# Rewriting the self-attention stage of a three-stage decoder layer

### What does this kernel compute?

```python
q, k, v = inputs @ WQ, inputs @ WK, inputs @ WV
score = (q @ k.T) / scale * band            # 100 x 100, the band multiplies
x = x + softmax(score) @ v                  # inputs = layernorm(x)

Q, K, V = (n @ W_Q.T + b_Q), (ctx @ W_K.T + b_K), (ctx @ W_V.T + b_V)   # n = layernorm(x), 16 heads of 64
scores = where(attn_mask, -10000.0, Q @ K.T / 8)
x = x + (softmax(scores) @ V) @ W_out.T + b_out

logits = xf @ Wg                            # xf = layernorm(x), top 2 of 16
for e in range(16):
    h = silu(xf @ W1[e] + b1[e]) * (xf @ W11[e] + b11[e])
    y = y + (h @ W2[e] + b2[e]) * gates[:, e]
x = x + y + silu(xf @ Ws1 + bs1) * (xf @ Ws11 + bs11) @ Ws2 + bs2
```

### Which lines change?

- Weights and biases of the cross-attention are loaded with two heads per 128 partitions in contiguous rows; the biases come as rows and are transposed on TensorE, in place of a load of single elements. The products with the biases become 16 products with a widened tile.
- In the self-attention the query and key weights are multiplied with each other first, so that one product over x replaces two. The layer norms use the statistics operation (bn_stats, bn_aggr) and one activation per batch. The sums of the softmax come from the activation that takes the exponential.
- The folding of the weights, and the transposes and splits of the first batch's context, are put in the order of TensorE, ScalarE and VectorE between the steps of the attention. GpSimd splits A and that context.
- This stage computes the queries of batches 0 and 1 only and leaves them in SBUF. The other 14 batches are computed inside the cross-attention, in groups of 4, 4, 4 and 2, the first group in the periods of batches 0 and 1.
- In the cross-attention the queries of a batch are loaded at 0.89 of the period before, not at 0.02. The mask is copied to DRAM one batch at a time, not all 16 at the start.

```diff
+QGROUPS = [(2, 4), (6, 4), (10, 4), (14, 2)]
+QCOLS = 4 * S
...
-Q_AT = (0.594, 0.647, 0.734, 0.787, 0.894, 0.947)
-Q_TURNS = (6, 5, 5, 0)
+Q_AT = {9: (0.110, 0.180, 0.240, 0.594, 0.647, 0.734, 0.787, 0.894, 0.947),
+        7: (0.110, 0.180, 0.240, 0.594, 0.647, 0.734, 0.787), 4: (0.594, 0.647, 0.734, 0.787)}
+Q_TURNS = [(0, 9), (0, 7)] + [(group, 4) for group in (1, 2, 3) for _ in range(4)]
...
+    out = [(-1.0, "n2", 0, 0), (-0.9, "copy", 1, 0)]
...
+        if b + 2 < NB:
+            out.append((period_at(first, b, 0.30), "copy", b + 2, 0))
         if b + 1 < NB:
-            out.append((first[b] + 0.02 * length, "q", b + 1, 0))
-            out.append((first[b] + 0.04 * length, "nat", b + 1, 0))
-        if b % GB == GB - 1 and b // GB + 2 < NGRP:
-            out.append((first[b] + 0.06 * length, "n2", b // GB + 2, 0))
+            if b:
+                out.append((period_at(first, b, 0.89), "q", b + 1, 0))
+            out.append((period_at(first, b, 0.04), "nat", b + 1, 0))
...
+SIDE = (["turn_w", "bias", "square"] + [f"v{c}" for c in range(NC)] + ["uw", "A0", "A1", "uwT", "A2", "A3",
+        "wo0", "wo1", "ctx0", "const", "ctx1"] + [f"q{h}" for h in range(4)] + ["ctx2"]
+        + [f"q{h}" for h in range(4, 8)] + ["VO0"] + [f"q{h}" for h in range(8, 12)] + ["VO1"]
+        + [f"q{h}" for h in range(12, 16)] + ["VO2", "VO3"])
+AT = {name: n for n, name in enumerate(SIDE)}
...
+                for n, b in enumerate((b_Q, b_K, b_V)):
+                    sp.dma_start(b_rows[n * H // 2:(n + 1) * H // 2, :], b.rearrange("(t p) -> t p", p=128))\
+                        .then_inc(b_in, 16)
+                sp.wait_ge(const_filled, NAT)
                 load_ctx(sp, nat, ctx_in[0], nat_in)
...
-                for t, w in ((wQ, W_Q), (wK, W_K)):
-                    act.dma_start(t[:, :, :], w.rearrange("(h j) d -> j h d", j=DK)).then_inc(wqk_in, 16)
-                for t, w in ((bQ, b_Q), (bK, b_K)):
-                    act.dma_start(t[:, :], w.rearrange("(h j) -> j h", j=DK), allow_slow_non_contiguous=True).then_inc(wqk_in, 16)
-                act.dma_start(wo[:, :], W_out).then_inc(wv_in, 16)
-                act.dma_start(wV[:, :, :], W_V.rearrange("(h j) d -> j h d", j=DK)).then_inc(wv_in, 16)
-                act.dma_start(bV[:, :], b_V.rearrange("(h j) -> j h", j=DK), allow_slow_non_contiguous=True).then_inc(wv_in, 16)
-                act.dma_start(bo[:, :], b_out.rearrange("(a d) -> a d", a=1)).then_inc(wv_in, 16)
...
+                for t, w in ((wsq, wq_s), (wsk, wk_s)):
+                    act.dma_start(t[:, :], w).then_inc(wsqk_in, 16)
+                act.dma_start(wsv[:, :], wv_s).then_inc(wsv_in, 16)
+                for t, w in ((wQ[:, :, :], W_Q), (wK[:, :, 0:D], W_K)):
+                    act.dma_start(t, w.rearrange("(t p) d -> p t d", p=128)).then_inc(wQK_in, 16)
+                act.dma_start(wo[:, :], W_out).then_inc(wo_in, 16)
+                act.dma_start(wV[:, :, :], W_V.rearrange("(t p) d -> p t d", p=128)).then_inc(wo_in, 16)
+                act.dma_start(bo[:, :], b_out.rearrange("(a d) -> a d", a=1)).then_inc(wo_in, 16)
...
+                def exp(c):
+                    act.wait_ge(s_least, c + 1)
+                    for b in range(c * CB, (c + 1) * CB):
+                        act.activation(pr[:, b, :], pr[:, b, :], ACT.Exp, bias=least[:, b:b + 1], scale=-1.0,
+                                       accum_out=rsum[:, b:b + 1]).then_inc(s_exp, 1)
...
+                copy_v(3)
+                copy_side("uw", uwT[:, :], side("uw", H, 2 * D + 1)).then_inc(done("uw"), 1)
+                copy_A(0)
+                exp(0)
+                copy_A(1)
+                exp(1)
+                copy_pT(0)
+                exp(2)
+                copy_pT(1)
+                copy_A(2)
+                exp(3)
+                copy_pT(2)
+                copy_A(3)
+                copy_pT(3)
+                for n in range(2):
+                    copy_side(f"wo{n}", woT[:, 4 * n:4 * n + 4, :], side(f"wo{n}", a=4)).then_inc(done(f"wo{n}"), 1)
+                root(0, NC)
+                normalise(0, NC)
+                root(1, NC + 1)
+                upper_ctx(0)
+                normalise(1, NC + 1)
+                upper_n2(0)
+                root(2, NC + 2)
+                normalise(2, NC + 2)
+                upper_ctx(1)
+                upper_n2(1)
+                root(3, NC + 3)
...
+                def statistics(c):
+                    batches = range(c * CB, (c + 1) * CB)
+                    for b in batches:
+                        last = dve.bn_stats(parts[:, b, :], xt[:, b, :])
+                    link(last)
+                    for b in batches:
+                        last = dve.bn_aggr(mv[:, b, :], parts[:, b, :])
+                    link(last)
+                    dve.tensor_scalar(var[:, c * CB:(c + 1) * CB], mv[:, c * CB:(c + 1) * CB, 1], EPS, None, ALU.add)\
                         .then_inc(var_ready, 1)
...
+                soften(0)
+                soften(1)
+                soften(2)
+                dve.wait_ge(side_ready, AT["uwT"] + 1)
+                turned = side("uwT", width=2 * H)
+                link(dve.tensor_copy(w_hi[:, :], turned[:, H:2 * H]))
+                dve.tensor_tensor(w_lo[:, :], turned[:, H:2 * H], w_hi[:, :].bitcast(F32), ALU.subtract)
+                dve.tensor_scalar(u[:, :], turned[:, 0:H], 0.125, None, ALU.mult).then_inc(done("uwT"), 1)
+                soften(3)
+                add(0)
+                statistics(0)
+                add(1)
+                statistics(1)
+                scales(0, NC)
...
+                def score_left(c):
                     pe.wait_ge(xT_copied, c + 1)
-                    pe.matmul(bank(c, width=CB * S), wsq[:, :], xnT[:, cols(c)], start=True, stop=True)\
-                        .then_inc(q_ready, 1)
...
+                def queries(h):
+                    begin(f"q{h}")
+                    if h % 8 == 0:
+                        pe.wait_ge(A_split, h // 4 + 2)
+                    dst = side(f"q{h}", width=2 * S)
+                    pe.matmul(dst, A_hi[:, h, :], n2hi[:, 0:2 * S], start=True, stop=False)
+                    pe.matmul(dst, A_hi[:, h, :], n2lo[:, 0:2 * S], start=False, stop=False)
+                    pe.matmul(dst, A_lo[:, h, :], n2hi[:, 0:2 * S], start=False, stop=True).then_inc(side_ready, 1)
...
+                begin("uw")
+                pe.wait_ge(biases_made, 3)
+                pe.wait_ge(wQK_in, 32)
+                for t in range(H // 2):
+                    pe.matmul(side("uw", H, D + 1), bQ[:, t, :], wK[:, t, :], start=(t == 0), stop=(t == H // 2 - 1))
+                for t in range(H // 2):
+                    last = pe.matmul(side("uw", H)[:, D + 1:2 * D + 1], bK[:, t, :], wQ[:, t, :], start=(t == 0),
+                                     stop=(t == H // 2 - 1))
...
+                turn_n(0)
+                turn_ctx(1)
+                turn_n(1)
+                pe.wait_ge(done("uwT"), AT["uwT"] // 4 + 1)
+                row_constants(0)
+                for h in range(4):
+                    queries(h)
+                turn_ctx(2)
+                turn_n(2)
...
+                pool.wait_ge(nat_in, 64)
+                for part in (slice(0, 4), slice(4, 8), slice(8, KT - 1)):
+                    link(pool.tensor_scalar(ctx0[0][:, part, :], nat[:, part, :], 1.0, 1.0, ALU.mult, ALU.mult))
+                    pool.tensor_tensor(ctx0[1][:, part, :], nat[:, part, :], ctx0[0][:, part, :].bitcast(F32),
+                                       ALU.subtract)
...
-                sp.wait_ge(zeroed, 3)
-                sp.wait_ge(mask_copied, 16 * 3)
...
                     if n == 0:
-                        wait(pe, q_in[i], 32 * (b // 2 + 1))
-                        wait(pe, prep_read, PREPS["ctx", b, 2] + 1)
+                        wait(pe, q_in[i], 32 * (b // 2))
+                        if b:
```

More of the change, by code:

```diff
@@ L373, in bank, with side, done, half @@
             return p if a is None else p.rearrange("p (a n) -> p a n", a=a)
[L376 to L383, removed]
+        def side(name, rows=128, width=512, a=None):
+            return bank(4 + AT[name] % 4, rows, width, a)
+        def done(name):
+            return side_done[AT[name] % 4]
+        def half(h):
+            return slice(h % 2 * DK, (h % 2 + 1) * DK)
+        def every_other(n):
+            first = n // 2 * 8 + n % 2
+            return slice(first, first + 7, 2)
+        NAT, IDENT_ONE, PADS, BAND_SET, ONES, EMPTY = range(1, 7)
+        FIRST_N2 = [2, 4, 8, 12]
         with nc.Block() as block:
@@ new lines, in _ @@
+                dve.wait_ge(side_ready, AT["const"] + 1)
+                dve.tensor_copy(const_row[:, :], side("const", S, D)).then_inc(done("const"), 1)
+                scales(3, NC + 3)
+                lower_ctx(1)
+                lower_n2(1)
+                row_constants(0)
+                for h in range(4):
+                    lower_q(h)
```

(77 more changed lines are left out.)

775 lines of the change are left out of this document (421 added, 354 removed).

### What does the profiler show before the change?

How to read it: one execution, slowest core, us unless ns; L and a number is a source line. 1 busy time by engine, 2 the same in 40 slices (tenths; PEclk the granted TensorE clock), 3 DMA queues, 4 the chain that set the end, 5 groups by cost and what they waited for, 6 DMA issues and landing times. The chain is left out here.

```text
span 1571.6 us, 28604 instructions
## 1 busy us (share of the span) xinstructions
PE 1419.9 (90%) x10207; PEld 1363.7 (87%) x10207; DVE 1087.2 (69%) x2479; ACT 859.3 (55%) x1568; POOL 886.3 (56%) x956
## 2 busy tenths in 40 slices
PE   3753899999999999999999999999999999956696
PEld 3632799999999999999999999999999999945585
DVE  2672576777777777777777777777767777658565
ACT  0312465656565656665666666655656565625453
POOL 0111766565666565657665656566666765415564
PEclk9966899999999999999999999999999999967898
DMA  9108342515131515151324232312121211024322
GB/s 231 69 0 256 126 134 59 147 34 158 30 99 39 150 40 138 40 148 33 97 61 128 60 121 67 111 34 94 32 95 62 69 35 34 11 75 126 96 63 90
DMA packets 157451, 137.16 MB, mean 87 GB/s; under 512 B 68502, under 2 KB 151759, under 8 KB 157039
## 3 DMA queue, kind: packets, MB, share of 16 engines
q1 hardware_dynamic: 148317, 128.85, 28.3%
q10 hardware_dynamic: 6882, 2.21, 0.9%
q0 software_dynamic: 2112, 4.29, 0.8%
HBM read 98.35 MB, written 42.13 MB: 89 GB/s over the span
## 5 line engine op out<-in xcount | busy, mean ns | idle before, releaser
L963 ACT CAST pT_hi<-banks 128x512 fp32r<-128x512 f32 (+1 forms) x672 | 358.5, 538 | 415.8 <-PE banks L1115 406.1
L1020 DVE TENSOR_TENSOR pT_lo<-banks,pT_hi 128x512 fp32r<-128x512 f32 (+1 forms) x576 | 356.8, 625 | 249.7 <-ACT pT_hi L963 246.7
L909 POOL TENSOR_SCALAR probs<-probs,row_inv 128x1408 f32<-128x1408 f32 x192 | 278.0, 1448 | 285.4 <-DVE row_inv L1066 284.7
L1115 PE MATMUL banks<-ident,probs 128*128 128x128 f32 (+1 forms) x2304 | 365.1, 274 | 5.4 <-POOL probs L911 3.9
L902 POOL TENSOR_SCALAR bias<-mask,c_all 128x1444 f32<-128x1444 uint8 (+1 forms) x208 | 306.6, 1474 | 110.0 <-DVE nmax L1008 80.6
L1144 PE MATMUL banks<-pT_hi,ctx_hi 128*128 128x256 f32 (+1 forms) x1056 | 326.6, 309 | 4.8 <-DVE ctxT_lo L1040 4.8
L954 ACT ACTIVATE probs<-probs,nmax 128x1448 f32<-128x1448 f32 x192 | 289.7, 1509 | 27.4 <-DVE nmax L1008 27.2
L1144 PE MATMUL banks<-pT_hi,ctx_lo 128*128 128x256 f32 (+1 forms) x1056 | 302.8, 287 | 0.0
L1144 PE MATMUL banks<-pT_lo,ctx_hi 128*128 128x256 f32 (+1 forms) x1056 | 301.6, 286 | 0.0
L1115 PEld LDWEIGHTS banks<-ident,probs 128*128 128x128 f32 (+1 forms) x2304 | 271.8, 140 | 16.5 <-DVE pT_lo L1020 5.0
L1099 PE MATMUL banks<-ctxT_hi,qh 128*128 128x362 f32 (+1 forms) x832 | 239.7, 369 | 1.6 <-DVE ctxT_lo L1037 1.5
(11 more groups left out here) (294 smaller groups left out, 1999.0 us busy)
## 6 DMA issues: line engine op xcount, KB each, us to landing
mask<-mask_dram SPq DMA_DIRECT2D x192, 180.5 KB, 2.3
q_dram<-stage SPq DMA_DIRECT2D x96, 200.0 KB, 3.2
qh<-q_dram SPq DMA_DIRECT2D x16, 800.0 KB, 4.5
ql<-q_dram SPq DMA_DIRECT2D x16, 800.0 KB, 6.1
nat<-in_ctx SPq DMA_DIRECT2D x16, 704.0 KB
mask_dram<-in_mask_BxSxS_bk SPq DMA_DIRECT2D x2, 2256.2 KB, 17.7
up_raw<-in_L_ffn_W SPq DMA_DIRECT2D x32, 128.0 KB, 2.6
xs_dram<-empty SPq DMA_DIRECT2D x1, 2600.0 KB, 8.3
```

What stands on the lines that cost most here:

```text
L909: pool.tensor_scalar(prob(j)[0:n, 0:FIRST], prob(j)[0:n, 0:FIRST], rinv[0:n, s:s + 1], 1.0, ALU.mult, ALU.mult)
L963: act.copy(pT_hi[tslot(b, j)][:, 0:w], banks[:, T_BANK + j % 2, 0:w]).then_inc(turned_hi, 1)
L1020: dve.tensor_tensor(p_lo, turn, p_hi.bitcast(F32), ALU.subtract).then_inc(turned_lo, 1)
L1115: last = pe.transpose(banks[0:m, T_BANK + j % 2, at_col:at_col + 128], prob(t)[:, c0:c0 + m], ident[:, :])
```

### How fast was the old version?

| | |
|---|---|
| median of three runs | 1571.64 us (1571.0 to 1575.2) |
| the profiled execution's own time | 1573.59 us |
| its span | 1571.6 us |
| TensorE busy | 1419.9 us (90%) |
| VectorE busy | 1087.2 us (69%) |
| ScalarE busy | 859.3 us (55%) |
| GpSimd busy | 886.3 us (56%) |
| first score product of the cross-attention | 160.13 us |
| last score products of the cross-attention | 1359.3 us |

### What was expected?

Waits between engines were taken to bound the first stage, TensorE the rest. Gains of 26, 18, 9.48 and 26 us were put at 80 us, less 5 us for added queries: net -75, 1497 us, range 1480 to 1517.

### Faster or slower?

New time over old: 0.9622, so faster.

The kernel after takes 1513.55 us (median of 4 runs, 1512.65 to 1515.03) against 1573.14 us for the kernel before (4 runs, 1571.0 to 1575.2): a ratio of 0.9622, with an interval from 0.9605 to 0.964, or 59.6 us less. The profiled span went from 1571.6 to 1512.0 us.

The account below looks back on a forecast made before the run.

Parts of the forecast that it names:

- ScalarE starts earlier: First stage: with contiguous bias loads ScalarE begins at about 8 us instead of 33.95, 26 us gained.
- A shorter tail behind the queries: From the last four heads' first query product to the first score product: 26.5 us become about 8, 18 gained.
- The query store's wait goes: End of the first stage: the 9.48 us wait for a query store disappears.
- The remaining 26 us from overlap: First stage: 26 us from overlap, as VectorE loses five-pass statistics, half the query work and many separate waits.
- VectorE set the stage: First stage: VectorE's remaining 50 us or so, with some 30 us of start and stalls, give its length, about 80 us.
- Two more batches in the TensorE-bound stage: Cross-attention: queries of two more batches, 48 products of 200 columns, add about 5 us, paid in full.
- The way to the other side: Cross-attention: late query loads awaited in each of 14 batches cost 85 us, time about 1582 us; slower given 0.03.

### Why was the prediction nearly right, and where its sum was off?

The prediction was 1497 us: 80 us off the first stage, 5 us added to the cross-attention, net 75. Measured were 1513.55 us, 59.6 off, near the upper end of the stated range of 1480 to 1517. The mechanism was right; the size of the first stage's gain was not: the first score product came at 97.11 us instead of the 80 predicted, so 63.0 us were gained where 80 were put down.

The main cause of the outcome is that first stage, which ends 63.0 us sooner. In the kernel before its engines wait one after the other (TensorE busy 78.4 of 160.1 us); the rewrite removes several of those waits. What the first stage gains is gained in the time, because the stage behind is bound by TensorE (busy 1193.2 of 1203.2 us) and simply starts earlier.

- **ScalarE starts earlier: right, somewhat too high.** Predicted were 26 us. With nothing but the three bias loads of the kernel before made contiguous, ScalarE began at 10.62 instead of 33.95 us and the first score product came 20.3 us earlier (160.13 to 139.85). This is the largest single part that was measured. The Trainium skill, page "DMA: Bandwidth & Descriptors", section "🎯 Rules for kernel authors", says that a transfer whose last dimension is not contiguous becomes one descriptor per element; the trace agrees, with 4002 packets on ScalarE's queue instead of 6882.
- **A shorter tail behind the queries: right.** Predicted were 18 us, from contexts and queries of the first batch that stay on the chip, with about 8 us left. From the first query product of the last four heads to the first score product it is 9.4 us after (87.68 to 97.11) and 26.5 before (133.65 to 160.13), 17.1 less. This is read from the two traces; it was not undone by itself.
- **The query store's wait goes: its price stays open.** It was put down with 9.48 us, the whole wait. The kernel after stores no queries in this stage, so the wait is gone, but no run took out the wait alone. With half of the queries and of their store in the kernel before, the wait stayed at 9.64 us; the 6.2 us which that gave at the first score product came from the products in front of the wait and the work behind it.
- **"The remaining 26 us from overlap": this is the term that was too large.** It bundled everything else and had no row of its own. Start and tail taken off, 63.0 - 20.3 - 17.1 = 25.6 us are left for the store's wait and the overlap together, where 9.48 + 26 = 35.5 were predicted; if the wait gave all of its 9.48 us, the overlap gave 16 and not 26. Two pieces of it were measured: the five-pass statistics put back into the kernel after cost 6.3 us; GpSimd's fill of 4.42 us and the copy ahead of it, which held up VectorE in the kernel before and which the prediction did not see, cost 3.6 us there: with the fill moved to GpSimd's start the transposes of x came that much sooner after their load. The parts come from single edits on two different kernels, so what is left for the merged query and key product and the interleaving, some 6 us on that reading, is a difference and not a measurement.
- **Why the overlap gave so little: the order of the interleaving.** The prediction let VectorE set the stage, with 50 us of work and some 30 us of start and stalls. VectorE's work came out lower, at 40.1 us; the rest of the 97.11 us, 57.0, it stood. The steps of the attention stood behind side work in the engines' programs. On ScalarE the first exponential had its input at 26.25 us and started at 37.74, behind copies for v and for the weight folding; VectorE waited 17.09 us, up to 47.81, for folded biases that only the queries need. With the same work put in another order (the attention's steps first, weight folding behind them) the second norm's statistics started at 36.45 instead of 50.64 us, the first score product came at 81.75, and the kernel took 1495.28 us. So the order in which the work was queued cost about 15 us of the first stage, part of which may be TensorE's clock, granted at 0.89 of its full speed over that stage instead of 0.80. That 81.75 lies close to the 80 predicted is no proof of the sum, whose terms for the start and the overlap were both too high; with three loads moved to SyncE and four more moves the first score product came at 73.03.
- **Two smaller costs inside the first stage.** ScalarE still starts behind its own DMA issues at 9.92 us; with three of them moved to SyncE it starts at 3.38 and the first score product comes 5.0 us earlier. TensorE's clock fell to 0.50 in the idle stretch around 36 to 39 us; with products in that stretch it held until the next one, and the gain was 2.2 us at the first score product.
- **Two more batches in the TensorE-bound stage: right.** Predicted were 5 us more; the stage grew from 1198.6 to 1203.2 us, and with the last group of two batches left out it was 1198.1.
- **The way to the other side did not occur.** Late query loads were feared at 85 us. The later transfer lands in 6.9 us and TensorE's waits in that stage list no query load.

The better order, the loads on SyncE and four small moves together take 1487.6 us, a ratio of 0.9449 (0.9433 to 0.9465) to the kernel before, against 0.9622 for the change as made.

### What carries over to other kernels?

Where engines interleave a latency chain with side work, put the chain's next step ahead of any side work that has to wait. Look in the trace for an engine idle in front of an instruction whose result is needed only much later, and for a step of the chain that starts long after its input is there (11.5 us for the first exponential here): the reordering gave 15.4 us at the first score product, the new statistics operation 6.3. Price an "overlap" term by walking the new order on each engine, and not by adding up the work that is left. Look at the first instruction of an engine and at what its own queue issued before it: three loads of single elements in the kernel before (20.3 us) and three contiguous loads in the kernel after (5.0 us) were plain gains of the stage.

### What did the hardware show that was not expected?

- An operation of VectorE on 4 elements per partition took 3.10 us while GpSimd was filling a buffer for 4.42 us (5.21 us in the unchanged kernel, where a copy of GpSimd's came just ahead); it ended when the fill did. With the fill moved away the same instruction took 0.64 us, to the end of another copy of GpSimd's, and 0.17 us where GpSimd stood idle; a reduction over 512 elements during the fill was not slowed (0.69 us). A reciprocal right behind the held operation took 3.02 us, against 0.17 with the fill gone; whether it was held itself or only stood behind the other is open.
- Issuing one contiguous weight load held ScalarE for 4.43 us, while the two weight loads issued just before it took 0.46 and 0.73 us. Issued from SyncE the same load took 0.36 us, and 0.61 in ScalarE's queue of the kernel before with contiguous bias loads; what holds the issue is open.
- With half of the bytes to store, the wait for the query store in the kernel before stayed as it was (9.64 against 9.48 us). What it consists of is open.
- TensorE's granted clock stayed at 0.50 from 39.3 to 56 us in the kernel after although TensorE was busy 5.24 of 6 us and then 6.00 of 6 us in the last two stretches; products that filled the idle time before did not change that beyond 44 us.
- Raising the clock at the start of the scores from 0.80 to 1.00 shortened the first pair of products from 0.94 to 0.57 us and left the time as it was (1487.38 against 1487.6 us). What paces the start of that stage was not settled.
